# Nine small copies per output stage: issued by VectorE around its first gatings instead of by ScalarE

**Trace summary.** The page is one execution under the profiler, slowest core; times in us unless marked ns, Lnnn a source line. Parts: engine busy times, 40 slices in busy tenths (PEclk is TensorE's granted clock), DMA queues, the critical chain, the costliest instruction groups (busy, mean ns, idle before and its releaser), DMA issues. The chain is left out here.

```text
span 1592.8 us, 26462 instructions
## 1 busy us (share of the span) xinstructions
PE 1358.8 (85%) x9020; PEld 743.7 (47%) x9025; DVE 1202.0 (75%) x2033; ACT 1001.4 (63%) x1614; POOL 448.3 (28%) x387
## 2 busy tenths in 40 slices
PE   5767797878796997799979998898889979996987
PEld 5516332222583332245559997222245537772443
DVE  5743677699698786789957777897699968997664
ACT  4685588734344887668856666556668765663655
POOL 5400398320000893320000000685320000002665
PEclk9897899999898998999989999898999999996999
DMA  9368210046785220379998886894078989996997
GB/s 347 126 187 302 94 53 1 1 142 199 260 300 202 80 93 1 133 268 345 339 330 295 302 308 222 299 359 183 13 281 342 345 327 371 418 414 213 390 399 297
DMA packets 152692, 381.60 MB, mean 240 GB/s; under 512 B 15728, under 2 KB 15984, under 8 KB 152432
## 3 DMA queue, kind: packets, MB, share of 16 engines
q1 hardware_dynamic: 140176, 356.64, 61.8%
q10 hardware_dynamic: 12384, 23.28, 4.0%
HBM read 191.11 MB, written 188.74 MB: 238 GB/s over the span
## 5 line engine op out<-in xcount | busy, mean ns | idle before, releaser
L1162 PE MATMUL banks<-work 128*128 128x256 f32 x1408 | 335.3, 386 | 22.1 <-DVE work L1233 11.8
L1162 PEld LDWEIGHTS banks<-work 128*128 128x128 f32 x1408 | 262.1, 195 | 68.7 <-issue 17.8
L714 PE MATMUL banks<-work,w 64*64 64x512 f32 x2048 | 262.6, 603 | 12.4 <-DVE work L941 9.6
L1517 POOL TENSOR_TENSOR xT<-xT,work 128x512 f32<-128x512 f32 x192 | 241.1, 1270 | 63.7 <-DVE work L1563 61.3
L941 DVE SCALAR_TENSOR_TENSOR work<-banks,bias,work 128x512 f32<-128x512 f32 x256 | 188.4, 748 | 37.9 <-PE banks L714 31.1
L830 ACT ACTIVATE work<-banks,bias 128x512 f32<-128x512 f32 x256 | 171.6, 685 | 55.8 <-PE banks L714 55.6
L1192 ACT COPY work<-banks 128x512 f32<-128x512 f32 x176 | 103.1, 586 | 141.5 <-PE banks L1162 140.5
L1563 DVE SCALAR_TENSOR_TENSOR work<-banks,bias,work 128x512 f32<-128x512 f32 x192 | 141.9, 747 | 45.4 <-ACT work L1489 27.6
L1332 POOL MEMSET work<- 32x2048 bf16 x4 | 7.2, 1799 | 562.6 <-issue 463.6
L1259 DVE TENSOR_TENSOR work<-work 128x512 f32<-128x512 f32 x176 | 120.9, 687 | 58.4 <-ACT work L1192 57.3
L714 PEld LDWEIGHTS banks<-work,w 64*64 64x64 f32 x2048 | 104.9, 134 | 127.6 <-DVE work L941 79.9
(11 more groups left out here) (168 smaller groups left out, 2143.4 us busy)
## 6 DMA issues: line engine op xcount, KB each, us to landing
hidden_rows<-work SPq DMA_DIRECT2D x128, 512.0 KB, 4.0
work<-hidden_rows SPq DMA_DIRECT2D x120, 512.0 KB, 6.6
products<-work SPq DMA_DIRECT2D x88, 512.0 KB, 3.9
work<-products SPq DMA_DIRECT2D x88, 512.0 KB, 5.1
work<-gate_rows SPq DMA_DIRECT2D x64, 512.0 KB, 5.9
work<-hidden SPq DMA_DIRECT2D x40, 512.0 KB, 5.8
work<-in_x SPq DMA_DIRECT2D x32, 512.0 KB, 4.9
gate_rows<-work SPq DMA_DIRECT2D x32, 512.0 KB, 3.3
```

The costliest lines, as they stand in the source:

```text
L714: mm = pe.matmul(out[side, :], w(name)[rows, side], h[rows, t % H, :], start=True, stop=True)
L1162: mm = pe.matmul(ZB[c % 2][:, r * N:r * N + N], a[:, kk, rows_of(r, c)], x[:, kk, :], start=(kk == 0), stop=(kk == 1))
L1517: pool.tensor_tensor(columns(t), columns(t), term[:, t % RING, :], ALU.add).then_inc(x_sb, 1)
```

**Old kernel.**

| | before |
|---|---|
| median time of 3 runs | 1596.15 us (1595.29 to 1603.28) |
| the profiled execution's own time | 1594.58 us |
| its span in the profile | 1592.8 us |
| busy: TensorE / VectorE / ScalarE / GpSimd | 1358.8 / 1202.0 / 1001.4 / 448.3 us |
| line 1325, ScalarE's copies | 36 x 616 ns |
| line 1517, GpSimd's additions of the first three output stages | 192 x 1270 ns, 63.7 us idle before them |
| line 1711, GpSimd's additions of the last output stage | 64 x 1269 ns, 61.0 us idle before them |

**Task.**

```python
z = jnp.einsum('bikc,bkjc->bijc', a, b)          # layers 1 and 2: b..jk, also 'bkid,bkjd'; layer 3: 'bkid,bkjd'
out = layer_norm(z, g, b)                        # needs 1/sqrt(var) of every pixel
layer 0:     x + sigmoid(xn @ Wg + bg) * (out @ Wz + bz)
layer 1:     x + (out @ po_w.T + po_b) * sigmoid(out @ go_w.T + go_b)
layer 2:     x + (out @ p_out_w.T) * gate        # gate made earlier, stored
layer 3:     x + (out * gate) @ W_out + b_out    # gate made earlier, stored
```

**Patch.** All nine copies of a stage go to VectorE. In `finish` it makes six of them between its second product with the factors and its first gating, and three after the gating of tile 4. In `finish_out` it makes three before each of its first three pairs of gatings. ScalarE makes none.

```diff
-    def copies(self, act, q):
-
-        act.wait_ge(self.split, 3)
+    def copies(self, dve, q):
+
         for n in range(3):
-            self.core.nc.scalar.copy(self.spread[32 * n:32 * n + 32, q, :],
-                                     self.three[32 * q:32 * q + 32, n, :]).then_inc(self.others, 1)
+            dve.tensor_copy(self.spread[32 * n:32 * n + 32, q, :],
+                            self.three[32 * q:32 * q + 32, n, :]).then_inc(self.others, 1)
 ...
     # finish, scalar
                 if t >= LAG:
                     square_sum(t - LAG)
-                if t in (4, 7, 10):
-                    roots.copies(act, t // 3)
 ...
     # finish, vector
             for s in range(UNITS):
                 normed(s + 1)
+                if s == 0:
+                    roots.copies(dve, 1)
+                    roots.copies(dve, 2)
 ...
                     if t == 2:
                         first_shift()
+                    if t == 4:
+                        roots.copies(dve, 3)
                     if t >= 3:
                         statistics(t - 3)
 ...
     # finish_out, scalar
                 if u >= 3:
                     keep(u - 3)
-                if u in (2, 3, 4):
-                    roots.copies(act, u - 1)
 ...
     # finish_out, vector
                 if u + 1 < PAIRS:
                     normed(u + 1)
+                if u < 3:
+                    roots.copies(dve, u + 1)
                 gated(u)
```

**Outcome.** About level: a run takes 0.34% less time than it did.

| | before | after |
|---|---|---|
| median time, 16 runs each | 1595.62 us | 1587.84 us |
| ratio after/before, 95% interval | | 0.9966 (0.9950 to 0.9981) |
| the profiled execution: own time, span | 1594.58, 1592.8 us | 1591.19, 1589.4 us |
| busy: VectorE / ScalarE | 1202.0 / 1001.4 us | 1217.4 / 978.3 us |

What follows compares the result with a forecast made beforehand. In the first two output stages ScalarE early, then GpSimd's additions, set the pace; VectorE is full in the third, transfers pace the last. Terms -3 - 3.5 + 1.5 - 1 = -6 us, shaded to 5: 1591 us, range 1585 to 1597.

Steps and rivals of the forecast that it cites:

- Sum: Whole kernel: stage terms -3 - 3.5 + 1.5 - 1 = -6 us, shaded to 5: 1591 us.
- First stage: First output stage: six copies fit free in VectorE's 2.76 us idle time, three trios leave ScalarE; 3 us off.
- Second stage: Second output stage: the same three trios of copies leave ScalarE; an estimated 3.5 us off.
- Third stage: Third output stage: ScalarE's copies cost nothing, VectorE is full; six copies add 1.0 us, later three 0.8; 1.5 us on.
- the later three copies: Third output stage: VectorE's later trio adds 0.8 us, of which some may hide in a wait.
- Last stage: Last output stage: transfers pace it, VectorE waits 29.9 us for loads, an earlier start is mostly waited away; 1 us off.
- stand in front of ScalarE's biased tiles: Last output stage: ScalarE's copies precede its biased tiles; an earlier start is mostly waited away; 1 us off.
- The way to the other side: First two stages: TensorE's slow start makes the holes, nothing gained, VectorE pays for copies; about 1603 us; no separate chance.

**Why the prediction came true in its sum, and where it missed.**

**The outcome and its cause.** The kernel became faster by 0.34%, 5.4 us. The main cause is that in the first two output stages ScalarE's nine small copies, 616 ns each, no longer stand between the sigmoids for which VectorE's gating and GpSimd's additions wait. With the change in these two stages alone the kernel took 0.9954 of the time of before (0.9926 to 0.9981). With the whole change, and ScalarE making nine copies of that size for nobody at its old places in those stages, it took 1.0012 (0.9992 to 1.0032): the gain was gone, though VectorE's copies were made as early as ever. VectorE's waits for ScalarE's sigmoids went from 27.6 us to 15.1 us with the change, and to 22.5 us with the copies for nobody. In the third and last stage, where no sigmoid stands behind the copies, the move costs time: changed there alone, the kernel took 1.0047 (1.0029 to 1.0065) of the time of before. How much of that is theirs is open, since in its trace 5.0 us more stood in the unchanged second stage, where TensorE's clock had fallen.

**Sum: forecast 1591 us, 5 us less; measured 1587.84 us, 5.4 us less by the ratio.** In the range and on the right side. That it came so close is in part luck: the first two stages gave 0.5 and 0.8 us less than forecast and the last one missed by 2.0 us in the pair of traces, whose stages add to -2.8 us only.

**First stage, forecast -3 us** for three trios of copies that leave ScalarE: held. The stage's length went from 107.26 to 104.73 us in the pair of traces, and from 107.85 to 104.8 us in the means of four traces and two. The six copies fit in VectorE's idle time of 2.76 us, as forecast; 1.59 us of it was left.

**Second stage, forecast -3.5 us** for the same three trios: the mechanism held, the size is -2.7 us in the pair. The prediction had nothing on the other part of the effect: TensorE waits behind ScalarE's copies too, and its clock can fall at such a hole. In two of four traces of this stage in its old form the granted clock fell to about 0.73 and 0.84 of 2.4 GHz in two stretches of 10 us, matmuls of 0.59 us took 1.06 us, and the stage took 113.3 us instead of 108.0 us. In the two traces with the form of the changed kernel it did not fall there, although TensorE idled 1.44 us for VectorE once. Why the same idle time of 1.16 us ahead of the same matmuls went with a fall of the clock in two kernels and not in two others stays open.

**Third stage, forecast +1.5 us** for VectorE's own copies, of which only 0.7 us would fit in a wait: the direction held, and +1.4 us in the pair; but over seven traces the means stand 3.2 us apart. The term mis-sized is the later three copies, forecast at 0.8 us in all by the 283 ns that such a copy takes at the stage's start. They take 1.88 us, since one of the three meets an addition of GpSimd and lasts 1249 ns. TensorE then idled 1.8 us for VectorE. With all nine copies ahead of GpSimd's first addition they took 2.81 us together, 312 ns each, and the third stage took 107.14 us instead of 110.15 us, a part of which goes with a higher clock at its start (0.61 instead of 0.54). In three of the four traces with the slow copy there the clock fell as well (0.84 or 0.85 over 10 us); those stages took 108.86, 108.96 and 111.44 us, where with ScalarE's copies and a like clock at the start it was 105.55 and 105.66 us.

**Last stage, forecast -1 us:** wrong in its sign. The step that failed is that the copies "stand in front of ScalarE's biased tiles", so that taking them away could only help a start that the transfers then wait away. VectorE is on the path at that start no less: of its nine copies the last three meet GpSimd's additions and took 1.89 to 3.06 us instead of 0.9 us, and TensorE then idled 2.1 to 3.3 us for the gating behind them, which it does not do with ScalarE's copies. In four of five traces its clock was 0.83 over the 10 us in which it was 1.00 before. In the pair of traces the stage is 1.0 us longer, in the means 2.8 us; with the last stage changed alone it took 149.52 us, as before, and the kernel 1.0014 (0.9986 to 1.0042). So no trace or time shows the forecast gain, and VectorE's delay at the start is shown; what the stage costs in the end is not.

**The way to the other side, about 1603 us:** the holes of the first two stages are due to TensorE's slow start and not to ScalarE's copies, so that nothing is gained. It did not happen, and the kernel with ScalarE's copies for nobody excludes it: it differs from the changed kernel in ScalarE's copies alone, and the gain was gone.

**What the slow copies wait for.** The slow copies are VectorE waiting for GpSimd: each but one lasts about one addition of GpSimd (1271 ns), each runs beside one, and none is slow where GpSimd is silent. The Trainium skill, "SBUF — State Buffer", section "SBUF: two separate sides", says that the port pair that VectorE and GpSimd share is "an exclusive lock, not a bandwidth split", held for the whole instruction by whichever started first, a GpSimd operation or a VectorE operation of the kinds that use the pair. The trace agrees: a copy of 284 ns became one of 1249 ns, and it ended 0.15 us after the addition that was running when it started. Two of three consecutive copies could be caught (284, 1249 and 1383 ns), so the winner of one turn is not safe in the next.

**What to carry to other kernels.**

A small task between the operations of the engine that others wait for can cost a good part of its length at each place, even if that engine is busy for only 63% of the time: three trios of 1.89 us cost about 2.5 to 3 us a stage here; ask what waits behind it, and whether the hole also lowers TensorE's clock. Before moving copies to VectorE, see whether GpSimd is working at that moment: copies ahead of its first operation cost 0.3 us each, one that meets it over 1.2 us. Judge each stage by its own sign, since here two stages gained and two did not. The kernel with the change in the first two stages only had the lowest ratio, 0.9954 (0.9926 to 0.9981), but its interval overlaps that of the whole change, 0.9966 (0.9950 to 0.9981), so that it is the faster of the two is not shown.

**What the runs showed of the hardware.**

- A copy of 32 x 512 bf16 takes 283 ns on VectorE and 616 ns on ScalarE; the former becomes 1241 to 1386 ns (once 514 ns) when it meets an addition of 128 x 512 f32 by GpSimd. VectorE's gatings, which read one operand from PSUM, kept their 0.75 us beside the same additions.
- GpSimd hardly suffers from it: an addition that met copies took up to 1382 ns, and the mean over the 192 additions of the first three stages is 1271 ns instead of 1270.
- After an idle time of 1.16 us, at the same place in the same order of work, TensorE went on at 2.4 GHz in two kernels and at 1.2 GHz in two others, whose stage was 5 us longer. An untouched stage can differ between two traces by as much as the whole effect of a change, so it has to be looked at too.
